# The shared FFN of the token stage as three fp32r products, its inner rows turned one product later, routing weights on POOL

## The edit

Weights and activations of the shared FFN are split into a high part (fp32r) and the remainder (fp32r); gate/up and down become three products each, the router product stays float32. ScalarE makes the high parts of the turned rows, VectorE the low parts. Turning a tile's inner rows moves from after down into the next tile's gate/up. Routing weights move from VectorE to POOL; the sum over 64 experts there is a tree of adds. On VectorE, group scores and their comparison move to the end of step 3 of their own group, the opening of groups to step 0 of the next, the last add of a tile comes a step later and stands between the two residual adds.

```diff
         w_gu = sb("w_gu", [P, 2, DC, F])
+        w_gu_high = sb("w_gu_high", [P, 2, DC, F], F32R)
+        w_gu_low = sb("w_gu_low", [P, 2, DC, F], F32R)
         w_down = sb("w_down", [P, FC, D])
+        w_down_high = sb("w_down_high", [P, FC, D], F32R)
+        w_down_low = sb("w_down_low", [P, FC, D], F32R)
...
+            def weigh(g, half):
+                pool.wait_ge(chosen_ready, g + 1)
+                after(pool, weights_ready, g)
+                nc.gpsimd.tensor_tensor(picked[:], scores[:, half], chosen[:, half], ALU.mult)
+                pool.drain()
+                nc.gpsimd.tensor_tensor(partial[:], picked[:, :, 0:E // 2], picked[:, :, E // 2:E], ALU.add)
+                pool.drain()
+                width = E // 4
+                while width >= 1:
+                    nc.gpsimd.tensor_tensor(partial[:, :, 0:width], partial[:, :, 0:width],
+                                            partial[:, :, width:2 * width], ALU.add)
+                    pool.drain()
+                    width //= 2
+                nc.gpsimd.tensor_scalar(total[:], partial[:, :, 0], 1e-20, 1.0 / ROUTED_SCALE, ALU.add, ALU.mult)
+                pool.drain()
+                nc.gpsimd.tensor_tensor(total[:], total[:], inverse[:], ALU.pow)
+                pool.drain()
+                after(pool, weights_stored, 16 * SUB * g)
+                nc.gpsimd.tensor_tensor(weights[:], picked[:], total[:].unsqueeze(2).to_broadcast([P, SUB, E]),
+                                        ALU.mult).then_inc(weights_ready, 1)
             def step(g, half, s, behind, ahead):
                 if s == 1 and ahead >= 1:
                     deviation(g + 1)
+                if s == SUB - 1 and behind >= 1:
+                    weigh(g - 1, 1 - half)
+            nc.gpsimd.memset(inverse[:], -1.0)
+            pool.drain()
             deviation(0)
...
-            def gate_up(g, s):
+            def gate_up(g, s, turned):
                 i = SUB * g + s
-                pe.wait_ge(xT_ready, i + 2)
+                pe.wait_ge(xT_high_ready, i + 2)
                 pe.wait_ge(h_made, i + 1)
-                for c in range(DC):
-                    last = nc.tensor.matmul(ps_gu[s % 2][:], xT[:, s % 2, c, :], w_gu[:, :, c, :],
-                                            start=(c == 0), stop=(c == DC - 1))
+                for j, (x, w) in enumerate(((xT_high, w_gu_high), (xT_high, w_gu_low), (xT_low, w_gu_high))):
+                    if x is xT_low:
+                        if turned:
+                            turn_h(*turned)
+                        pe.wait_ge(xT_low_ready, i + 2)
+                    for c in range(DC):
+                        last = nc.tensor.matmul(ps_gu[s % 2][:], x[:, s % 2, c, :], w[:, :, c, :],
+                                                start=(j == 0 and c == 0), stop=(j == 2 and c == DC - 1))
                 last.then_inc(gu_done, 1)
...
             def down(g, s):
                 i = SUB * g + s
-                pe.wait_ge(hT_ready, i + 2)
+                pe.wait_ge(hT_high_ready, i + 2)
                 pe.wait_ge(out_made, i + 1)
-                for c in range(FC):
-                    last = nc.tensor.matmul(ps_o[:], hT[:, s % 2, c, :], w_down[:, c, :],
-                                            start=(c == 0), stop=(c == FC - 1))
+                for j, (x, w) in enumerate(((hT_high, w_down_high), (hT_high, w_down_low), (hT_low, w_down_high))):
+                    if x is hT_low:
+                        pe.wait_ge(hT_low_ready, i + 2)
+                    for c in range(FC):
+                        last = nc.tensor.matmul(ps_o[:], x[:, s % 2, c, :], w[:, c, :],
+                                                start=(j == 0 and c == 0), stop=(j == 2 and c == FC - 1))
                 last.then_inc(o_done, 1)
             def turn_h(g, s):
...
-                gate_up(g, s)
+                if s > 0:
+                    previous = (g, s - 1)
+                elif behind >= 1:
+                    previous = (g - 1, SUB - 1)
+                else:
+                    previous = None
+                gate_up(g, s, previous)
                 if after_this:
                     route(after_this[0], after_this[2])
-                if s > 0:
-                    down(g, s - 1)
-                elif behind >= 1:
-                    down(g - 1, SUB - 1)
-                turn_h(g, s)
+                if previous:
+                    down(*previous)
                 if s == SUB - 1 and behind >= 1:
                     count(g - 1, 1 - half)
...
             walk(pe, step)
+            turn_h(G - 1, SUB - 1)
             down(G - 1, SUB - 1)
             count(G - 1, 1)
         @block.scalar
         def _(act):
...
                 nc.scalar.copy(xT[:, s % 2], ps_x[:]).then_inc(xT_ready, 1)
+                nc.scalar.copy(xT_high[:, s % 2], ps_x[:]).then_inc(xT_high_ready, 1)
...
-                nc.scalar.copy(hT[:, s % 2], ps_h[:]).then_inc(hT_ready, 1)
+                nc.scalar.copy(hT_high[:, s % 2], ps_h[:]).then_inc(hT_high_ready, 1)
...
             def step(g, half, s, behind, ahead):
-                if s > 0:
-                    keep_h(g, s - 1)
-                elif behind >= 1:
-                    keep_h(g - 1, SUB - 1)
                 if s == 1 and behind >= 2:
                     keep_counts(g - 2, half)
                 if s == 1 and ahead >= 2:
...
                     keep_x(g, s + 1)
                 elif ahead >= 1:
                     keep_x(g + 1, 0)
+                if s > 0:
+                    keep_h(g, s - 1)
+                elif behind >= 1:
+                    keep_h(g - 1, SUB - 1)
                 sigmoid(g, s)
...
+            act.wait_ge(w_loaded, 16 * 4)
+            nc.scalar.copy(w_gu_high[:], w_gu[:]).then_inc(w_high_ready, 1)
+            nc.scalar.copy(w_down_high[:], w_down[:]).then_inc(w_high_ready, 1)
             walk(act, step)
             keep_h(G - 1, SUB - 1)
...
                                                op0=ALU.mult, op1=ALU.mult).then_inc(shift_ready, 1)
+            def keep_low(g, s):
+                i = SUB * g + s
+                v.wait_ge(xT_high_ready, i + 2)
+                v.wait_ge(gu_done, i + 1)
+                nc.vector.tensor_tensor(xT_low[:, s % 2], ps_x[:], xT_high[:, s % 2].bitcast(F32),
+                                        ALU.subtract).then_inc(xT_low_ready, 1)
+            def keep_h_low(g, s):
+                i = SUB * g + s
+                v.wait_ge(hT_high_ready, i + 2)
+                v.wait_ge(o_done, i + 1)
+                nc.vector.tensor_tensor(hT_low[:, s % 2], ps_h[:], hT_high[:, s % 2].bitcast(F32),
+                                        ALU.subtract).then_inc(hT_low_ready, 1)
             def hidden(g, s):
...
-            def open_groups():
...
+            def open_groups():
                 v.drain()
                 for s in range(SUB):
...
-                v.drain()
-                nc.vector.reciprocal(total[:], total[:])
-                v.drain()
-                after(v, weights_stored, 16 * SUB * g)
-                nc.vector.scalar_tensor_tensor(out=weights[:], in0=picked[:], scalar=ROUTED_SCALE,
-                                               in1=total[:].unsqueeze(2).to_broadcast([P, SUB, E]),
-                                               op0=ALU.mult, op1=ALU.mult).then_inc(weights_ready, 1)
             def step(g, half, s, behind, ahead):
                 if s < 2 and ahead >= 1:
-                    for t in (2 * s, 2 * s + 1):
-                        residual(g + 1, 1 - half, t)
+                    residual(g + 1, 1 - half, 2 * s)
+                if s >= 2:
+                    finish(g, half, s - 2)
+                elif behind >= 1:
+                    finish(g - 1, 1 - half, s + 2)
+                if s == 1 and behind >= 1:
+                    v.drain()
+                if s < 2 and ahead >= 1:
+                    residual(g + 1, 1 - half, 2 * s + 1)
                     spread(g + 1, 1 - half, (2 * s, 2 * s + 1))
                 if s == 1 and ahead >= 1:
                     variance()
                 if s == 2 and ahead >= 1:
                     shifts(g + 1)
+                if s == 0 and behind >= 1:
+                    open_groups()
+                if s < SUB - 1:
+                    keep_low(g, s + 1)
+                elif ahead >= 1:
+                    keep_low(g + 1, 0)
+                if s > 0:
+                    keep_h_low(g, s - 1)
+                elif behind >= 1:
+                    keep_h_low(g - 1, SUB - 1)
                 hidden(g, s)
-                if behind >= 1:
-                    if s == 0:
-                        group_scores(g - 1, 1 - half)
-                    elif s == 1:
-                        open_groups()
-                    elif s == 2:
-                        choose(g - 1, 1 - half)
-                    else:
-                        weigh(g - 1, 1 - half)
-                if s > 0:
```

(100 more changed lines are left out.)

## The computation

```python
x = x + ssm(layernorm(x))            # selective state-space layer, over time
xn = layernorm(x)
scores = sigmoid(xn @ w_router)      # 64 experts in 8 groups
swb = scores + b_router
# open the 4 groups whose two best swb sum highest; pick the 8 best experts in them
topk_w = 2.5 * scores[picked] / (sum(scores[picked]) + 1e-20)
y = sum over picked e: topk_w * (silu(xn @ we_gate[e]) * (xn @ we_up[e])) @ we_down[e]
shared = (silu(xn @ ws_gate) * (xn @ ws_up)) @ ws_down
out = x + y + shared
```

## Baseline

| what | value |
|---|---|
| profiled execution | 4088.8 us, span 4087.0 us |
| token stage's walk, by the timeline | about 302 to 857 us |
| 500 to 600 us: TensorE, VectorE, ScalarE, POOL busy | 91.7, 56.3, 26.6, 3.0 us |
| 500 to 600 us: granted clock of TensorE | 0.98 |
| group scores and comparison, VectorE (L922 at 858.24 us to L954's end at 862.49) | 4.25 us |
| inner product, VectorE, each of two multiplications (L906, L909) | 0.42 us |
| routing weights, VectorE, per group (L985, L987, L989, L991, L994) | 0.42, 0.42, 0.17, 0.18, 0.43 us |
| expert stage | about 900 to 4087 us |

### Profiler output for the unedited kernel

How to read it: one execution, slowest core, us unless ns; L and a number is a source line. 1 busy time by engine, 2 the same in 40 slices (tenths; PEclk the granted TensorE clock), 3 DMA queues, 4 the chain that set the end, 5 groups by cost and what they waited for, 6 DMA issues and landing times.

```text
span 4087.0 us, 110080 instructions
## 1 busy us (share of the span) xinstructions
PE 3666.0 (90%) x16856; PEld 2789.2 (68%) x16857; DVE 2328.0 (57%) x5809; ACT 1370.5 (34%) x4031; POOL 1603.3 (39%) x1208
## 2 busy tenths in 40 slices
PE   6719999959999999999999999999999999999997
PEld 3305544427777777777777777777777777777775
DVE  5364555555556665656555555555555566555653
ACT  2212222213333333334333333333333333333332
POOL 1100000014445454444444454445444445544443
PEclk9959999979999999999999999999999999999998
DMA  3422222235666665667666666566666566666654
GB/s 112 110 64 91 95 90 95 88 82 106 142 141 131 146 151 115 149 134 162 119 132 122 162 126 136 117 150 129 119 121 135 114 160 150 130 134 149 132 102 76
DMA packets 216177, 502.40 MB, mean 123 GB/s; under 512 B 46587, under 2 KB 46715, under 8 KB 215360
## 3 DMA queue, kind: packets, MB, share of 16 engines
q0 software_dynamic: 129024, 320.94, 41.7%
q1 hardware_dynamic: 86592, 177.77, 13.3%
q10 hardware_dynamic: 512, 3.15, 0.4%
HBM read 1115.65 MB, written 191.41 MB: 320 GB/s over the span
## 4 chain that ended last, share of the span: by engine, by line
PE 68%; issue 5%; DMA 2%; DVE 1%; ACT 1%; DVEq 0%; ACTq 0%; POOLq 0%; POOL 0%; SPq 0%
PE e_ps_gu L1438 38%; PE e_ps_y L1455 19%; PE e_ps_x L1407 6%; PE e_ps_h L1465 4%; DMA out<-e_y,e_y_ids 2%; PE e_ps_find L1420 1%; DVE e_w_low L1570 1%; ACT e_w_high L1507 0%; DVE e_h L1590 0%; ACT e_silu L1526 0%; DMA e_w_raw<-in_L_ffn_we_down 0%; DVE e_below L1613 0%; ACTq L1301 0%; DVEq L1301 0%; DVE e_y L1597 0%
## 5 line engine op out<-in xcount | busy, mean ns | idle before, releaser
L1381 POOL DMA_INDIRECT out<-e_y,e_y_ids x576 | 943.2, 1638 | 1443.2 <-ACT e_weight L1519 827.7
L1373 POOL DMA_INDIRECT e_x<-token_rows,e_x_ids x576 | 609.9, 1059 | 270.8 <-issue 174.5
L1438 PE MATMUL e_ps_gu<-e_w_high,e_xT_high 128*128 x2304 | 680.7, 417 | 1.4 <-DVEq L1573 1.3
L1438 PE MATMUL e_ps_gu<-e_w_high,e_xT_low 128*128 x2304 | 635.2, 397 | 0.0
L1438 PE MATMUL e_ps_gu<-e_w_low,e_xT_high 128*128 x2304 | 633.9, 397 | 0.0
L1597 DVE TENSOR_SCALAR e_y<-e_ps_y,e_weight 128x512 f32 (+1 forms) x576 | 430.5, 747 | 321.6 <-PE e_ps_y L1455 297.1
L1578 DVE TENSOR_TENSOR e_xT_low<-e_ps_x,e_xT_high 128x512 fp32r<-128x512 f32 x576 | 397.8, 691 | 241.3 <-ACT e_xT_high L1515 137.0
L1438 PEld LDWEIGHTS e_ps_gu<-e_w_high,e_xT_low 128*128 128x128 f32 x2304 | 435.5, 189 | 106.8
L1438 PEld LDWEIGHTS e_ps_gu<-e_w_low,e_xT_high 128*128 128x128 f32 x2304 | 433.4, 188 | 103.6
L1526 ACT ACTIVATE e_silu<-e_ps_gu 128x256 f32<-128x256 f32 x576 | 222.0, 385 | 787.3 <-PE e_ps_gu L1438 743.0
L1438 PEld LDWEIGHTS e_ps_gu<-e_w_high,e_xT_high 128*128 128x128 f32 x2304 | 396.1, 192 | 69.5 <-issue 3.1
(11 more groups left out here) (245 smaller groups left out, 3901.4 us busy)
## 6 DMA issues: line engine op xcount, KB each, us to landing
e_w_raw<-in_L_ffn_we_gate SPq DMA_DIRECT2D x576, 512.0 KB
e_w_raw<-in_L_ffn_we_up SPq DMA_DIRECT2D x576, 512.0 KB
e_w_raw<-in_L_ffn_we_down SPq DMA_DIRECT2D x576, 512.0 KB
a_x<-in_L_attn_x SPq DMA_DIRECT2D x64, 256.0 KB, 3.6
t_x_in<-in_L_attn_x SPq DMA_DIRECT2D x64, 256.0 KB, 2.8
token_rows<-t_xn SPq DMA_DIRECT2D x64, 256.0 KB, 3.0
out<-t_y_out SPq DMA_DIRECT2D x64, 256.0 KB, 2.0
e_x<-token_rows,e_x_ids POOLq DMA_INDIRECT x576
```

The lines of the kernel that those rows point to most:

```text
L1373: pool.indirect_dma_start(x[:, s % XS, :], None, k.rows, bass.IndirectOffsetOnAxis(x_ids[:, s:s + 1], 0)) \
L1381: pool.indirect_dma_start(k.out, bass.IndirectOffsetOnAxis(y_ids[:, s:s + 1], 0), y[:, s % YS, :], None, compute_op=ALU.add).then_inc(adde ...
L1438: last = nc.tensor.matmul(ps_gu[s % 2][:], x[:, s % 2, c, :], w[:, c], start=(n == 0), stop=(n == 3 * DC - 1))
```

## On the chip

The kernel needs nearly the same time, 0.21% less.

The changed kernel takes 4083.55 us (median of 13 runs, 4077.32 to 4088.64) against 4092.11 us (13 runs, 4083.76 to 4099.53) for the kernel before: ratio 0.9979, 95% interval 0.9970 to 0.9987.

What follows compares the result with a forecast made beforehand. TensorE was taken to set the token stage's pace, busy 91 to 93%. Products 59 us, minus 28 for the residual-add wait and 6 for down's wait, gave 25 us gained: 4064 us, range 4036 to 4092.

Steps and rivals of the forecast that it cites:

- The products lose 0.92 us per tile, 59 us in all: Token stage, TensorE: gate/up and down as fp32r products save 0.59 + 0.33 us per tile, 59 us over 64 tiles.
- The wait for the residual add gets 1.5 to 2 us longer per group, 24 to 32 us: Token stage: group scores before the next group's first residual add lengthen TensorE's wait in 16 groups; 28 us in the sum.
- Down waits 6 us for the low part of the inner rows: Token stage, TensorE: a small wait of down on the inner rows' low part costs about 6 us.
- Splitting the weights costs 5 us, the routing's tail gives them back: Kernel start: splitting weights costs about 5 us; the shorter tail of the routing returns it, leaving nothing in the sum.
- The clock stays up in the likely case; a fall of 1.7 us per group was put down as the strongest way to no gain: Token stage: longer stops slow TensorE's clock; 1.7 us per group eats the gain, with more VectorE waiting 4097 us.

## Review

### Why the prediction was right in direction and wrong in size

Forecast were 25 us gained, measured were 8.6 (4092.1 to 4083.55 us). The main cause of the small gain is TensorE's clock. The fp32r products save some 63 us, but in nearly every group TensorE stands for 2.2 to 2.9 us behind VectorE's group scores and then works for some 6 us at half clock (1.2 instead of 2.4 GHz), and this takes 35 to 40 us back. With unused products filling that stop, and nothing else changed, the kernel took 4045.9 us instead of 4083.6, its granted clock in the token stage was 1.00 instead of 0.90, and its token stage ended 35 and 40 us earlier than in two profiles of the changed kernel. By the ratios to the kernel before (0.9878 against 0.9979) that is worth 1.0%, 41 us.

- *The products lose 0.92 us per tile, 59 us in all.* The mechanism held, and the size too: a tile at full clock went from 6.89 to 5.80 us, but not every tile gains as much. Over a whole group, stops and slow stretches left out, it is 3.9 us, 0.98 a tile, 63 us over 64 tiles. Down fell by 0.29 us to 1.48. Turning the inner rows within gate/up, and a router product that takes 0.81 us instead of 0.94 to the start of down, add to it.
- *The wait for the residual add gets 1.5 to 2 us longer per group, 24 to 32 us.* A group makes these state products in the first two of its four steps. In step 0 the wait did grow, from 0.8 to 0.9 us up to 2.2 to 2.9. Overlooked was step 1, where the same move shortened it from about 1.8 to 0.78 us: group scores had stood there before. From 330 to 850 us the wait grew by 9.1 us, from 37.4 to 46.5, so this term was three times too large.
- *Down waits 6 us for the low part of the inner rows.* It waited once, 0.9 us. Another wait of down, 4.9 us for a tile's last add, came once, at the end of the stage.
- *Splitting the weights costs 5 us, the routing's tail gives them back.* The first state product of the walk came 6.2 us later (306.93 against 300.74), and the first group made that good. The tail gave nothing back but lost: TensorE's last product of the token stage came 24.9 us earlier than before, the table stage 17.3. The last group's weights, now on POOL, waited 14.4 us for the store of the weights before them, against 8.4 on VectorE before; in a second profile of each kernel it was 14.0 and 8.2. In SyncE's order these stores stand behind the last outputs and the last counts, and the last output now comes behind the last choice of experts instead of ahead of it. That this order is the reason was not tried.
- *The clock stays up in the likely case; a fall of 1.7 us per group was put down as the strongest way to no gain.* This is the step that failed: the sum has no term for the clock. The fall came, in 13 of 14 groups, at 2.4 us a group (33.7 against 31.3 us with the stop filled). It does not need the new products: the kernel before with only the group scores and their comparison moved fell from a clock of 0.98 to 0.90-0.94 and took 4155.7 us, 60 more; over thirteen groups the longer stop took 45 us there and the half clock 33, and 23 came back elsewhere.

The parts add up over the thirteen groups that were compared: 51 us from the products and 7 from slow stretches that the kernel before had itself, in four of the thirteen, minus 8 of longer wait and 31.5 of half clock (438.0 against 406.5), makes 18.5 us; measured were 18.7, from 456.7 us before to 438.0 after. That a gain was left at all is in part luck: the wait, forecast 19 us too large, made up for half of the clock that was left out.

From 280 to 300 us, where TensorE does a few products between waits, the granted clock is 0.50; from 400 to 800 us it is 1.00 with the stop filled and 0.90 to 0.91 with it empty. Of the way a clock falls, the Trainium skill says in "TensorE: Matmul & The Clock Gate", Part 1, "What's actually happening", that "the default state is throttled, and activity releases the throttle". These stretches agree with it.

What stays open is some microseconds behind the token stage. From the table stage's first product to the end of the kernel it took 3206.4 and 3205.0 us in two profiles of the kernel before and 3223.1 and 3223.7 us in two of the changed one; 3210.9 with the group scores moved in the kernel before, 3215.0 with the stop filled. By the medians the loss can hardly be as large as 17 us: the token stage ended 13.6 us earlier in the mean of these profiles, and 8.6 us arrived. The 576 expert tiles, whose code did not change, took 3130 us in both profiles of before and 3146 and 3150 us after; with the stop filled 3134. With as many unused products put at the idle start of the token stage instead, the tiles took 3138.5 us, but the whole part behind again 3222.3, and there was no gain in time. So where the instructions lie isn't shown to be the reason, and no other was found.

### What to carry to other kernels

A stop on TensorE can be charged twice: once for its length, and once for the slow stretch behind it, here 2.4 us a group after a stop of 2.2 to 2.9. When work is moved on another engine, look for the one buffer that TensorE waits for right behind its new place, and price the clock as the likely case, not as the worst, if the stop grows past those that the profile already shows to slow it now and then. Filling such a stop with unused products is a quick way to read the cost of the clock, apart from that of the wait.

### What the runs showed of the hardware

- Stops of 2.2 to 2.9 us lowered the clock in 13 of 14 groups, though TensorE was busy 90% of the stretch; stops of 1.7 to 2.1 us in the kernel before did so in four of thirteen; stops of at most 0.8 us, in the groups of the run with the stop filled, never did. In the changed kernel a group with a stop of 2.3 us kept the full clock in one execution and lost it in another, so the length alone does not decide.
- Filling a stop made the kernel 38 us faster (4083.6 to 4045.9), 41 by the ratios, although TensorE did more work.
- POOL's last multiplication of the routing weights takes 0.61 us. Where one of VectorE's adds for the group scores began while it ran, the add took 0.45 to 0.63 us instead of 0.19 and ended with it (503.64 against 503.60 us); where the two lay apart it took 0.19 in every group. From 430 to 760 us these are the groups with the longer stops, 2.9 us against 2.2 to 2.3. No run moved the two apart on purpose.
- Single executions of one kernel differ by ten microseconds and more (4083.76 to 4099.53 for the kernel before), so one profile of each was not enough to place the last few.
